# Loops written out in two attentions and over the layers, and a row shift moved from TensorE to SyncE transfers

## The edit

The loops of causal attention, of local attention and over the layers are written out as straight code (the loops inside the feed-forward part, and SyncE's loop over the tiles of attention, stay). In the feed-forward part, SyncE brings both halves of the shifted tile into its buffer with four transfers, which wait until the tile two before has been normalised; the two products, the two copies and the shift matrices are gone. The weights of the next layer's attention are issued after the transfers of tiles 0 and 1.

```diff
@@ -353,10 +353,7 @@
                     do(c + off, (par + off) % 2, piece)
             for c in range(CA_FIRST, CA_LOOP_FROM):
                 cycle(c, c % 2)
-            with eng.Fori(0, (CA_LOOP_TO - CA_LOOP_FROM) // 2) as i:
-                for k in range(CA_LOOP_FROM, CA_LOOP_FROM + 2):
-                    cycle(2 * i + k, k % 2)
-            for c in range(CA_LOOP_TO, CA_LAST + 1):
+            for c in range(CA_LOOP_FROM, CA_LAST + 1):
                 cycle(c, c % 2)
...
@@ -1223,7 +1219,8 @@
         unit_done, qT_done, kT_done, val_done = ([S(f"{x}{k}") for k in range(2)] for x in ("unit_done", "qT_done", "kT_done", "val_done"))
         probT_done, rden_done, zn_done, znT_done = ([S(f"{x}{k}") for k in range(2)] for x in ("probT_done", "rden_done", "zn_done", "znT_done"))
         mid_done, out_done = S("mid_done"), S("out_done")
-        a_filled, xs_half, xs_done, stats_done, mv_done = S("a_filled"), S("xs_half"), S("xs_done"), S("stats_done"), S("mv_done")
+        xs_loaded = [S(f"xs_loaded{k}") for k in range(2)]
...
-            with eng.Fori(0, (LOOP_TO - LOOP_FROM) // 4) as i:
-                for k in range(LOOP_FROM, LOOP_FROM + 4):
-                    cycle(4 * i + k, k % 2)
-            for c in range(LOOP_TO, LAST_CYCLE + 1):
+            for c in range(LOOP_FROM, LAST_CYCLE + 1):
                 cycle(c, c % 2)
...
+                def load_shifted(l, tile):
+
+                    n, par = l * ALL_TILES + tile, tile % 2
+                    sp.wait_ge(xn_done, n + 1)
+                    now, before = at(keep.y_mid, tile), at(keep.y_mid, tile, 1)
+                    sp.dma_start(xs[:, par, 0:HALF], now[:, 0:HALF]).then_inc(xs_loaded[par], 16)
+                    sp.dma_start(xs[1:113, par, HALF:], now[0:112, HALF:]).then_inc(xs_loaded[par], 16)
+                    sp.dma_start(xs[113:P, par, HALF:], now[112:P - 1, HALF:]).then_inc(xs_loaded[par], 16)
+                    sp.dma_start(xs[0:1, par, HALF:], before[P - 1:P, HALF:]).then_inc(xs_loaded[par], 16)
+
                 load_attention(0)
...
@@ -1329,16 +1333,21 @@
                     load_blocks(l, ALL_TILES - 2, 0)
                     load_blocks(l, ALL_TILES - 1, 1)
                     sp.wait_ge(mid_done, (l + 1) * ALL_TILES + 1)
+                    load_shifted(l, 0)
+                    load_shifted(l, 1)
                     if more:
                         load_attention(l + 1)
+                    for tile in range(2, ALL_TILES):
+                        load_shifted(l, tile)
                     sp.wait_ge(out_done, (l + 1) * ALL_TILES + 2)
                     sp.nop(nofuse=True)
-                with sp.Fori(0, DEPTH - 1) as l:
+                for l in range(DEPTH - 1):
                     layer(l, True)
                 layer(DEPTH - 1, False)
                 for k in range(2):
                     sp.wait_ge(vb_loaded[k], 16 * VB_DMAS * DEPTH * ALL_TILES // 2)
                     sp.wait_ge(rows_loaded[k], 16 * ROW_DMAS * DEPTH * ALL_TILES // 2)
+                    sp.wait_ge(xs_loaded[k], 16 * ROW_DMAS * DEPTH * ALL_TILES // 2)
                 sp.wait_ge(wa_loaded, 16 * WA_DMAS * DEPTH)
                 sp.wait_ge(wf_loaded, 16 * WF_DMAS * DEPTH)
...
@@ -1440,7 +1449,7 @@
                 pool.sem_inc(yb_done, 1)
                 pool.sem_inc(prod_done, 2)
                 make_tables(0)
-                with pool.Fori(0, DEPTH) as l:
...
@@ -1520,11 +1529,6 @@
                         n = l * ALL_TILES + sc
                         pe.wait_ge(xn_done, n + 3)
                         pe.transpose(ps[:, B_BANK, 0:P], xn[:, par], keep.ident[:]).then_inc(b_filled, 1)
-                    if sa is not None:
-                        n = l * ALL_TILES + sa
-                        pe.wait_ge(xs_done, n + 1)
-                        pe.matmul(ps[:, A_BANK, 0:HALF], shift[:, 0, :], at(keep.y_mid, sa)[:, HALF:], start=True, stop=False)
-                        pe.matmul(ps[:, A_BANK, 0:HALF], shift[:, 1, :], at(keep.y_mid, sa, 1)[:, HALF:], start=False, stop=True).then_inc(a_filled, 1)
...
@@ -1628,12 +1631,7 @@
                 def ff(l, sa, sc, sd, par):
                     if sa is not None:
                         n = l * ALL_TILES + sa
-                        dve.wait_ge(xn_done, n + 1)
-                        dve.tensor_copy(xs[:, par, 0:HALF], at(keep.y_mid, sa)[:, 0:HALF]).then_inc(xs_half, 1)
-                        dve.wait_ge(a_filled, n + 1)
-                        dve.tensor_copy(xs[:, par, HALF:], ps[:, A_BANK, 0:HALF]).then_inc(xs_done, 1)
-                        dve.wait_ge(xs_done, n + 2)
-                        dve.wait_ge(xs_half, n + 1)
+                        dve.wait_ge(xs_loaded[par], 16 * ROW_DMAS * (n >> 1) + 16 * ROW_DMAS)
                         dve.bn_stats(stats[:], xs[:, par]).then_inc(stats_done, 1)
...
@@ -1654,7 +1652,7 @@
                         dve.wait_ge(yb_done, n + 2)
                         dve.tensor_tensor(at(keep.y_in, sd), ps[:, E_BANK, 0:P], yb[:, par], ALU.add).then_inc(out_done, 1)
 
-                with dve.Fori(0, DEPTH) as l:
```

More of the change, by code:

```diff
@@ L1162, in local_phase @@
         has_prev = m.sb("lo_has_prev", [P, TILES])
-        shift = m.sb("lo_shift", [P, 2, P])
         rows = [m.sb(f"lo_rows{s}", [P, P]) for s in range(2)]
@@ L1225, in local_phase @@
         mid_done, out_done = S("mid_done"), S("out_done")
-        a_filled, xs_half, xs_done, stats_done, mv_done = S("a_filled"), S("xs_half"), S("xs_done"), S("stats_done"), S("mv_done")
+        xs_loaded = [S(f"xs_loaded{k}") for k in range(2)]
+        stats_done, mv_done = S("stats_done"), S("mv_done")
         var_done, rstd_done, xn_done, b_filled, xnT_done = S("var_done"), S("rstd_done"), S("xn_done"), S("b_filled"), S("xnT_done")
@@ L1273, in _ @@
             def _(sp):
-                for dst, src in ((ln, "ln"), (rotary, "lo_rotary"), (mask, "lo_mask"), (shift, "lo_shift")):
+                for dst, src in ((ln, "ln"), (rotary, "lo_rotary"), (mask, "lo_mask")):
                     sp.dma_start(dst[:], keep.dram[src]).then_inc(loaded, 16)
@@ L1362, in _ @@
                     pool.sem_inc(unit_done[k], 1)
-                pool.wait_ge(loaded, 80)
+                pool.wait_ge(loaded, 64)
                 def make_tables(l):
@@ L1442, in _ @@
                 make_tables(0)
-                with pool.Fori(0, DEPTH) as l:
+                for l in range(DEPTH):
                     attention_steps(pool, l, attention, POOL_ORDER)
@@ L1549, in ff @@
                         last.then_inc(e_filled, 1)
-                pe.wait_ge(loaded, 80)
-                with pe.Fori(0, DEPTH) as l:
+                pe.wait_ge(loaded, 64)
+                for l in range(DEPTH):
                     pe.wait_ge(wa_loaded, (l + 1) * 16 * WA_DMAS)
@@ L1561, in _ @@
             def _(dve):
-                dve.wait_ge(loaded, 80)
+                dve.wait_ge(loaded, 64)
                 dve.sem_inc(diff_done, 1)
@@ L1570, in _ @@
                     dve.sem_inc(sumsq_done[k], 1)
-                dve.sem_inc(xs_done, 1)
                 dve.sem_inc(a_done, 2)
@@ L1744, in ff @@
                         act.activation(gelu[:, par], gate[:, par], ACT.Gelu).then_inc(gelu_done, 1)
-                with act.Fori(0, DEPTH) as l:
+                for l in range(DEPTH):
                     act.preload_act_table_set("natural_log_exp_and_others")
@@ L1812, in shape_tables @@
     t["lo_mask"] = np.where(np.stack([first] + [hidden] * (TILES - 1), 1), -1e30, 0.0)
-    t["lo_shift"] = np.stack([np.eye(P, k=1), np.eye(P, k=1 - P)], 1)
     t["ident"] = np.eye(P)
```

## The computation

```python
# x: (4, 1024, 128), float32; 4096 rows are 32 tiles of 128
x = x + causal_attention(layernorm(x)) + dense(layernorm(x))      # 16 heads of 64
xn = layernorm(x)
x = x + full_attention(xn) + local_layers(xn)

def shift_tokens(t):                      # the second half of each row comes from the row before
    a, s = jnp.split(t, 2, -1)
    s = jnp.pad(s, ((0, 0), (1, 0), (0, 0)))[:, :-1]
    return jnp.concatenate([a, s], -1)

def ffn_layer(x, g, bln, W1, b1, W2, b2):
    mu = x.mean(-1, keepdims=True)
    var = ((x - mu) ** 2).mean(-1, keepdims=True)
    xn = (x - mu) / jnp.sqrt(var + 1e-05) * g + bln
    hg = xn @ W1 + b1
    a, gate = jnp.split(hg, 2, -1)
    return a * jax.nn.gelu(gate, approximate=False) @ W2 + b2

for i in range(6):                        # local_layers: attention in windows of 32, then feed-forward
    x = attn_layer(shift_tokens(x), Wqkv[i], q_scale[i], k_scale[i], Wo[i]) + x
    x = ffn_layer(shift_tokens(x), ln_g[i], ln_b[i], W1[i], b1[i], W2[i], b2[i]) + x
```

## The kernel as it stood

| What | Measured |
| --- | --- |
| time, median of 3 (lowest to highest) | 6439.47 us (6430.16 to 6446.17) |
| profiled execution: its time, its span | 6448.22 us, 6446.4 us |
| busy share TensorE, VectorE, ScalarE, GpSimd | 87%, 68%, 53%, 42% |
| mean granted clock of TensorE | 0.949 |
| three neighbouring jumps in local attention: TensorE idle before the next matmul | 4.81, 4.67, 4.53 us |
| causal attention: three cycles, with, without and with a jump in them, between equal points | 42.35, 37.39, 43.62 us |
| full attention: 1024 score products, TensorE idle just before them in all | 31.0 us, 18.8 us of it for VectorE |
| feed-forward part of one layer, first copy to last sum | 3610.28 to 3720.18 us |
| issue on SyncE of the four transfers of one tile of rows, medians | 0.520, 0.570, 0.885, 0.592 us |

### Its profile

The page is one execution under the profiler, slowest core; times in us unless marked ns, Lnnn a source line. Parts: engine busy times, 40 slices in busy tenths (PEclk is TensorE's granted clock), DMA queues, the critical chain, the costliest instruction groups (busy, mean ns, idle before and its releaser), DMA issues. The chain is left out here.

```text
span 6446.4 us, 231520 instructions
## 1 busy us (share of the span) xinstructions
PE 5614.4 (87%) x85568; PEld 3695.1 (57%) x85568; DVE 4392.2 (68%) x8640; ACT 3401.4 (53%) x6460; POOL 2720.2 (42%) x3781
## 2 busy tenths in 40 slices
PE   4999999965999978898898889888988898988897
PEld 3777777741222236666666656665666666656666
DVE  4555555556888857776777767777776776677776
ACT  2555555532888855553555455544554455545553
POOL 2000000002111136665666566656665665566665
PEclk9999999986999999999999999999999999999999
DMA  0000000000000022221222122222222122212221
GB/s 29 2 2 2 2 2 2 2 3 1 1 1 1 1 69 70 69 66 29 73 66 70 37 66 67 68 54 52 69 71 64 37 71 66 68 35 69 70 67 39
DMA packets 215506, 263.02 MB, mean 41 GB/s; under 512 B 96302, under 2 KB 111660, under 8 KB 213548
## 3 DMA queue, kind: packets, MB, share of 16 engines
q1 hardware_dynamic: 214572, 248.75, 15.1%
HBM read 27.33 MB, written 4.19 MB: 5 GB/s over the span
## 5 line engine op out<-in xcount | busy, mean ns | idle before, releaser
L1378 POOL TENSOR_TENSOR lo_rot<-lo_by_cos,lo_by_sin 128x512 f32<-128x512 f32 x768 | 968.6, 1272 | 477.5 <-DVE lo_by_sin L1597 456.5
L1467 PE MATMUL lo_ps<-lo_wqkv,lo_xT 128*128 128x512 f32 x2304 | 1138.8, 617 | 29.1 <-DVEq L1599 14.6
L1595 DVE TENSOR_TENSOR lo_by_cos<-lo_ps,lo_tables 128x512 f32<-128x512 f32 x768 | 529.1, 689 | 384.6 <-ACT lo_square L1690 259.6
L1404 POOL TENSOR_TENSOR lo_unit<-lo_rot,lo_rnorm 128x1024 f32<-128x1024 f32 x384 | 723.0, 1904 | 15.1
L994 DVE TENSOR_REDUCE fa_row_max<-fa_ps 128x1 f32<-128x512 f32 x1024 | 648.3, 684 | 99.4 <-PE fa_ps L923 90.9
L1725 ACT COPY lo_znT<-lo_ps 128x512 f32<-128x512 f32 x384 | 225.1, 586 | 820.6 <-PE lo_ps L1510 820.6
L1467 PEld LDWEIGHTS lo_ps<-lo_wqkv,lo_xT 128*128 128x128 f32 x2304 | 403.9, 196 | 360.0 <-issue 284.1
L1690 ACT ACTIVATE lo_square<-lo_ps 128x512 f32<-128x512 f32 x768 | 455.7, 593 | 260.0 <-PE lo_ps L1467 175.1
L1028 ACT ACTIVATE fa_prob<-fa_ps 128x1024 f32<-128x1024 f32 x512 | 509.2, 1024 | 118.3 <-PE fa_ps L933 73.4
L1604 DVE TENSOR_REDUCE lo_sumsq<-lo_square 128x8 f32<-128x512 f32 x768 | 491.2, 681 | 93.1 <-DVE lo_by_sin L1597 53.5
L1472 PEld LDWEIGHTS lo_ps<-ident,lo_unit 128*128 128x128 f32 x3072 | 357.7, 141 | 208.7 <-issue 192.2
(11 more groups left out here) (182 smaller groups left out, 11341.5 us busy)
## 6 DMA issues: line engine op xcount, KB each, us to landing
lo_vb<-lo_val SPq DMA_DIRECT2D x1152, 130.0 KB
lo_vb<-lo_val SPq DMA_DIRECT2D x768, 65.0 KB
lo_wqkv<-in_Wqkv SPq DMA_DIRECT2D x6, 1536.0 KB, 7.1
lo_rows<-y_in SPq DMA_DIRECT2D x192, 32.0 KB
lo_rows<-y_in SPq DMA_DIRECT2D x192, 28.0 KB
lo_wo<-in_Wo SPq DMA_DIRECT2D x6, 512.0 KB, 8.8
lo_rows<-y_in SPq DMA_DIRECT2D x192, 3.8 KB
lo_rows<-y_in SPq DMA_DIRECT2D x192, 0.2 KB
```

Of the source, the lines that this page charges most:

```text
L1378: pool.tensor_tensor(rot[:, c].rearrange("p h d -> p (h d)"), by_cos[:, c % 2], by_sin[:, c % 2], ALU.add).then_inc(rot_done[c], 1)
L1404: pool.tensor_tensor(unit[:, a:b].rearrange("p c h d -> p (c h) d"), rot[:, a:b].rearrange("p c h d -> p (c h) d"), rnorm[:, a:b].rearrang ...
L1467: last = pe.matmul(bank_of(piece), xT[par][:], wqkv[:, col:col + 512], start=True, stop=True)
L1595: dve.tensor_tensor(oc, src, table(0, 0, LOC_HD), ALU.mult).then_inc(rot_parts[c], 1)
```

## Expected

TensorE was taken to bound attention, VectorE and its exchanges with GpSimd the feed-forward part. 6439 - 294 (jumps) + 138 (feed-forward loss) gave about 6283 us, stated as 6275 us, range 6185 to 6365 us.

## Timing with the edit

Faster: a run takes 4.9% less time than it did.

| What | Before | After |
| --- | --- | --- |
| median of 4 runs (lowest to highest) | 6434.82 us (6420.03 to 6446.17) | 6121.45 us (6117.92 to 6124.33) |
| ratio to before, 95% interval | | 0.9514 (0.9492 to 0.9536) |
| span of the profiled execution | 6446.4 us | 6115.8 us |
| mean granted clock of TensorE | 0.949 | 0.967 |
| causal attention, first to last maximum | 1254.5 us | 1183.4 us |

The kernel became 4.9% faster. A fill is the stretch from the last sum of the layer before to the end of the layer's first tile of attention (in the first layer it starts with VectorE's first instruction). By the marks of the last four lines, which are starts and ends of VectorE's instructions, the span lost 71 us in causal attention, 271 us in local attention and 20 us in the fills, and gave 28 us back in the feed-forward parts: 334 us together, against 331 us of span.

A forecast was written before the change was run, and what follows sets the result against it.

The forecast's parts named there:

- The price of a jump: TensorE's jumps back in attention: 6 us each in local, 216 us; about 78 us for 14 in causal; straight code removes both.
- The loss in the feed-forward part: Feed-forward part, shift brought by transfers: 23 us lost a layer, 138 us in all.
- ring of transfers over two buffers: Feed-forward: issues, landing, statistics to normalised tile; 7.1 us for two tiles, 0.45 us a tile over before, 14 us a layer.
- the first tiles: Feed-forward part, head of each layer: the first tile adds some 4 us.
- the next layer's weights in the same queue: Feed-forward part: weights put into the transfers' queue behind tile 1 add some 5 us a layer.
- the landing: Feed-forward ring: the last of a tile's four transfers lands about 2.4 us after its issue ended.
- The two copies that left VectorE: Feed-forward part, bounded by VectorE and its exchanges with GpSimd: two copies leave VectorE, some 0.4 us a tile.

## Afterwards

### Why the prediction was right on the direction and wrong on the size

**The main cause.** The gain comes from TensorE's instruction stream. In the kernel before, at each jump back of its loops over attention TensorE stood idle, about 4.9 us in local and 3.4 us in causal attention, until its instructions had been fetched again, and then ran its next matmuls at a granted clock of 0.50 (for 8.1, 4.8 and 3.3 us behind three neighbouring jumps of local attention). Straight code has no such jump: local attention lost 271 us of its 3098 us (177 us of idle time, 94 us of slow matmuls), causal attention 71 us of 1255 us (48 and 23 us), 342 us together; the span fell by 331 us, since the fills at the start of the layers gained 20 us more and the feed-forward parts gave 28 us back. With the loops written out alone, and the shift as before, the kernel took 6114.6 us against 6121.5 us for the whole change, ratios of 0.952 and 0.951 that cannot be told apart. With TensorE's loop over local attention alone put back, 242 us came back.

**It is the fetch and not the jump.** With two cycles a turn in place of four in TensorE's loop, TensorE jumped 78 times and not 36 times, and the kernel took 6058 us and not 6355 us; instructions fetched by its queue fell from 12.06 to 4.34 MB. A cycle has about 313 matmuls and as many weight loads, so two cycles are about 1,250 instructions, fetched once, and four about 2,500, fetched at every jump. Causal attention's turn before the change, about 1,950 instructions, was fetched at every jump too, and stood 3.1 to 4.0 us. So the runs put the size that TensorE still holds between 1,250 and 1,950 (counted in matmuls and weight loads alone). The Trainium skill, page Runtime: NRT & Kernel Launch, section Instruction fetch mechanics, says that the fetch is sequential, that a taken jump to a target outside a window of two pages forces a new fetch, that a block is 16 KiB or 256 instructions, and that TensorE holds 2,048 instructions. The runs agree on the new fetch. A window of two such blocks is too small for the turn of 1,250 instructions that was held. Whether 2,048 is the size no run here shows: the turn of 1,950 that was not held has more instructions than this count takes in, its jump for one. It also says that crossing a block in straight code is mostly hidden; the runs differ, with 125 us of waits for issue in straight code that fell to 17 us in the short loop.

**The price of a jump: right in kind, too small.** I took 6 us a jump, 216 us for 36 in local attention and 78 us for 14 in causal attention, 294 us. Measured were 271 / 36 = 7.5 us and 71 us. The 271 us hold other costs than TensorE's jumps. With the other three engines' loops alone put back, the kernel was 77 us slower than the change. And in looped code the mask of the score product waited 0.2 us in most cycles, 27 us in all; I had not counted either.

**The fills** at the start of the layers brought 20 us more that I had put at nothing. The first rows of a layer reached TensorE 4.1 us after the last sum and not 7.3 us (3569.13 - 3565.03 against 3727.43 - 3720.18), 16 us in five layers; with the loops alone written out it is 4.1 us too.

**The loss in the feed-forward part: the step that failed.** I forecast 138 us: 84 us from a ring of transfers over two buffers, "about 7.1 us for two tiles, 3.55 us a tile", 24 us for the first tiles and 30 us for the next layer's weights in the same queue. Measured were 28 us. The ring is there, but is 5.8 us long where VectorE's normalisation is short, 2.9 us a tile: four issues 2.65 us, landing 1.1 us, statistics to normalised tile 2.0 us. In the 58 of 192 tiles with a long normalisation it is about 6.4 us, 3.2 us a tile, with 2.7 us from statistics to normalised tile. The mis-sized term is the landing: I read 2.4 us from the first rows of a layer in the kernel before, and it is 1.1 us in the ring. At that same place it is 1.3 us after the change and 1.2 us with the loops alone written out, so the reading belonged to a layer's start in looped code and not to the transfer. With the right landing the step is 3.07 us on average, no longer than the 3.11 us of before, and the ring's 84 us were not there (6 us less). The other two terms were: 13 us at the first tiles, and 24.3 us for six steps where weights are loaded against 19.5 us where none are, 24 us in five layers (without weights the six steps are 0.5 us shorter than before).

**The two copies that left VectorE** were worth 0.4 us a tile by their own time, and at most 0.1 us of the step: 2.97 us with them, 2.90 us without them, both where the normalisation is short. The 2.90 us are from a kernel with four buffers for the shifted tile in place of two, which breaks the ring of the transfers; the feed-forward parts fell by only 26 us there, held by a chain of gate, GELU, next scaled tile and product of 2.88 us in which no copy takes part.

**What the feed-forward steps also depend on.** With the loops written out alone these parts took 20 us longer, in code that had not changed. VectorE's normalisation takes 0.35 us, or 1.0 to 1.1 us where GpSimd's product of gate and GELU starts within 0.1 us of it; long ones rose from 84 to 154 of 192. The traces show this in every tile; no run moved the one against the other. Four kernels with the feed-forward code of the change, which differ from it in the loops of local attention alone, took 678 to 701 us in these parts, so the 28 us are uncertain by some 10 us.

**What stays open:** why the two instructions meet in more tiles in one kernel than in another, and which of VectorE, ScalarE and GpSimd pays the 77 us for its loop.

### What to carry to other kernels

Where the engine that sets the pace stands idle for "issue" at the head of every loop turn, count the instructions of a turn and what its instruction queue fetched: a turn that has to be fetched again costs idle time and the slow matmuls behind it, and there are two cures, straight code and a shorter turn. The shorter turn can win over both, since it spares the fetches inside the body too: here 6058 us against 6121 us for straight code. Price a new transfer by its landing in steady traffic (1.1 us here) and not at the start of a layer behind the jumps (2.4 us), and check that the work taken off an engine lies on the ring that sets the step. When a step changes though its code has not, look for an instruction whose own duration changed.

### What the runs showed of the hardware that I had not expected

- A jump on TensorE cost 0.3 us of idle time with a turn of about 1,250 instructions, 3.1 to 4.0 us with one of about 1,950, and 4.9 us on average with one of about 2,500.
- Straight code is not free of fetch waits: bursts of 128 small matmuls and their weight loads waited 125 us in all for issue in straight code, and 17 us when the loop kept its instructions.
- In an idle stretch of 4.67 us the granted clock fell to 0.50, and it was still there 7.7 us after the matmuls had resumed; at two neighbouring jumps it was 4.8 and 3.3 us. Slow matmuls are a third of the gain in local attention, 94 of 271 us.
- VectorE's normalisation of a tile of 128x128 took 0.35 us, and 1.0 to 1.1 us whenever GpSimd's product of 128x341 started within 0.1 us of it: 84 of 192 tiles before, 154 with the loops alone written out, 58 after the change, 5 with four buffers.
